# A recurrent scan with a mixture of experts beside it: GpSimd's row scatters and gathers are paced by the scan's state instead of its product, and ten scatters instead of five are unpaced

## The diff under test

Three places change. Both kinds of indirect DMA on POOL wait for `state` where they waited for `product`, with the same value: the wait is met when DVE has written the state with which a step begins, not when PE has finished that step's product. And UNPACED is 10 instead of 5, so that ten scatters wait for nothing of the scan, and each later one waits for a step that lies five earlier.

```diff
-        UNPACED = 5
+        UNPACED = 10
...
                             at = (q * 2 + j) - UNPACED
                             if at >= 0:
-                                pool.wait_ge(sem("product"), scan_turn(at))
+                                pool.wait_ge(sem("state"), scan_turn(at))
...
-                            pool.wait_ge(sem("product"), scan_turn((LATE_GATHERS if n >= NB // HALVES else GATHERS) + (q % Q) * 2 + j))
+                            pool.wait_ge(sem("state"), scan_turn((LATE_GATHERS if n >= NB // HALVES else GATHERS) + (q % Q) * 2 + j))
```

## The program it belongs to

```python
def step(state, bc):                       # the scan over T = 512 tokens, per batch row
    b_t, c_t = bc
    s = state @ A_bar + b_t
    s = _layernorm(s, ln_st_g, ln_st_b)
    return (s, c_t * s)
...
topw, topi = jax.lax.top_k(logits, K)      # K = 2 of E = 8 experts per token
topw = jax.nn.softmax(topw, axis=-1)
w_dense = jnp.sum(jax.nn.one_hot(topi, E, dtype=xn.dtype) * topw[..., None], axis=-2)
h = _gelu(jnp.einsum('bsd,edh->ebsh', xn, ew1) + eb1[:, None, None, :])
eo = jnp.einsum('ebsh,ehd->ebsd', h, ew2) + eb2[:, None, None, :]
moe_out = jnp.einsum('ebsd,bse->bsd', eo, w_dense)
...
x = x + s * g                              # s: the scan's branch, g: silu of the expert branch
```

## Where the time went without the edit

| | |
|---|---|
| median of 3 runs | 444.23 us |
| lowest, highest | 440.57, 444.43 us |
| the profiled execution: own time | 444.23 us |
| its span, first to last instruction | 442.4 us |
| busy: PE, DVE, ACT, POOL | 350.9, 298.0, 203.3, 149.4 us |
| mean granted TensorE clock | 0.883 of full speed |

### Profiler output for the unedited kernel

The page is one execution under the profiler, slowest core; times in us unless marked ns, Lnnn a source line. Parts: engine busy times, 40 slices in busy tenths (PEclk is TensorE's granted clock), DMA queues, the critical chain, the costliest instruction groups (busy, mean ns, idle before and its releaser), DMA issues.

```text
span 442.4 us, 11929 instructions
## 1 busy us (share of the span) xinstructions
PE 350.9 (79%) x4219; PEld 250.8 (57%) x4219; DVE 298.0 (67%) x1380; ACT 203.3 (46%) x577; POOL 149.4 (34%) x187
## 2 busy tenths in 40 slices
PE   1737979889999999898999798766789867778840
PEld 1727956665656577576686674655467423334630
DVE  3887349965777677777666364766857536576993
ACT  1125864113333266464575364577475433464210
POOL 5060000164655455550002452344000355551242
PEclk9967967796999999999999698899888969899655
DMA  8279000030111348578275576268034211110112
GB/s 269 61 226 329 13 0 0 3 144 31 42 42 42 107 149 291 183 258 281 93 255 181 170 225 203 95 207 268 26 120 152 60 43 44 38 44 20 49 51 96
DMA packets 52679, 54.34 MB, mean 123 GB/s; under 512 B 6648, under 2 KB 38559, under 8 KB 52639
## 3 DMA queue, kind: packets, MB, share of 16 engines
q1 hardware_dynamic: 37695, 38.21, 25.4%
q0 software_dynamic: 4096, 8.43, 6.9%
q10 hardware_dynamic: 10848, 7.25, 5.3%
HBM read 14.11 MB, written 16.56 MB: 69 GB/s over the span
## 4 chain that ended last, share of the span: by engine, by line
PE 52%; DVE 27%; ACT 9%; issue 7%; DMA 2%; another core or an unknown queue 1%; SPq 0%; DVEq 0%; ACTq 0%
PE bank L1082 16%; PE bank L1431 6%; PE bank L1440 5%; PE bank L364 5%; DVE xpad L1222 5%; DVE wT L974 3%; DVE ring L986 2%; PE bank L1404 2%; PE bank L1397 2%; ACT desk L1534 2%; PE bank L1413 2%; DVE late L986 1%; PE bank L1421 1%; ACT xpad L1265 1%; PE bank L423 1%
## 5 line engine op out<-in xcount | busy, mean ns | idle before, releaser
L1672 POOL DMA_INDIRECT pulls<-expert_rows,slots x64 | 61.0, 953 | 140.1 <-PE bank L1082 94.5
L1082 PE MATMUL bank<-Mrep,wT 32*32 32x64 f32 x2560 | 71.8, 227 | 32.7 <-DVE wT L974 25.1
L1082 PEld LDWEIGHTS bank<-Mrep,wT 32*32 32x32 f32 x2560 | 47.0, 108 | 86.2 <-issue 84.6
L1658 POOL DMA_INDIRECT sorted_rows<-late,slots x64 | 61.6, 962 | 58.0 <-PE bank L1082 48.7
L1534 ACT ACTIVATE desk<-bank,record 128x128 f32<-128x128 f32 x156 | 48.7, 363 | 50.4 <-PE bank L1431 42.6
L986 DVE SCALAR_TENSOR_TENSOR ring<-bank,Rho,Dv 128x64 f32<-128x64 f32 x124 | 35.2, 284 | 52.1 <-PE bank L1082 47.5
L1431 PE MATMUL bank<-desk,record 128*128 128x128 f32 x312 | 58.3, 312 | 1.3 <-DMA record<-experts 1.0
L1440 PE MATMUL bank<-record,desk 128*128 128x129 f32 x312 | 51.4, 289 | 9.2 <-ACT desk L1534 9.2
L364 PE MATMUL bank<-bias,ones 128*128 128x512 bf16 x165 | 52.3, 422 | 0.0
L1440 PEld LDWEIGHTS bank<-record,desk 128*128 128x128 f32 x312 | 43.5, 202 | 11.2 <-issue 10.9
L1431 PEld LDWEIGHTS bank<-desk,record 128*128 128x128 f32 x312 | 42.9, 199 | 9.2 <-issue 1.6
(11 more groups left out here) (318 smaller groups left out, 623.6 us busy)
## 6 DMA issues: line engine op xcount, KB each, us to landing
record<-experts SPq DMA_DIRECT2D x78, 290.5 KB
sorted_rows<-zero_rows SPq DMA_DIRECT2D x2, 2496.0 KB, 17.4
expert_rows<-rows_out ACTq DMA_DIRECT2D x12, 322.5 KB
desk<-sorted_rows SPq DMA_DIRECT2D x12, 320.0 KB
X<-in_L_attn_x ACTq DMA_DIRECT2D x4, 512.0 KB, 6.6
out<-experts SPq DMA_DIRECT2D x8, 256.0 KB, 2.1
expert_rows<-rows_out ACTq DMA_DIRECT2D x6, 193.5 KB
desk<-sorted_rows SPq DMA_DIRECT2D x6, 192.0 KB
```

The source lines that it names most:

```text
L1082: t = pe.matmul(psY[q], wT[q, 32 * c:32 * c + 32], Mrep[q, c, :], start=(c == 0), stop=(c == 1))
L1658: pool.indirect_dma_start(sorted_rows[h], bass.IndirectOffsetOnAxis(ap=slots[:, j, q:q + 1], axis=0), z_rows[:, q, :], None)\
L1672: pool.indirect_dma_start(pulls[:, n % 3, j, s, :], None, expert_rows[n // (NB // HALVES)], bass.IndirectOffsetOnAxis(ap=slots[:, j, q:q + ...
```

## Measured

Slower: a run takes 8.4% more time than it did.

The changed kernel takes 480.72 us (median of 4, 479.4 to 481.56) beside 444.15 us of the kernel before. The ratio is 1.0841, 95% interval 1.0779 to 1.0904: slower by 36.6 us. The profiled execution took 482.1 us with a span of 480.3 us, 37.9 us more than the span of before.

A forecast was written before the change was run, and what follows sets the result against it. It took the DVE-PE loop, held by POOL's indirect DMAs, as the bound. 8.9 + 8.6 - 1.1 + 5.0 + 8.6 - 1.3 + 2.5 + 5 = 36.2 us on 444.2 gave 480 us, range 462 to 497.

The forecast's parts named there:

- What bounds the kernel: DVE-PE loop, 95 to 407 us: POOL's indirect DMA delays the product's signal to DVE until 1.43 us behind its start.
- The wait on `state`: Paced steps: DMA starts 0.56 us behind L986 instead of 0.17, so a held step grows 0.39 us to 1.99.
- Round by round: Growth of paced steps: 8.9 us in round 0, 8.6 - 1.1 in 1, 5.0 in 2 and 3, 8.6 - 1.3 in 4.
- one bunch of 1.25: First gathers let go together, at n = 0 and n = 4: each group gets one more DMA, 2 x 1.25 = 2.5 us.
- UNPACED and round 0: Start of scan: ten unpaced scatters run to about 108 us, +5 us (2 to 8); 24 other steps of round 0, 8.9.
- The clock: TensorE's clock may be lower more often: left at nothing, up to 10 us in rounds 1 to 3, in the upper end.
- the hold belongs to the shared wait: Rival: lag comes from DVE and POOL both waiting for `product`; the change removes it, 430 us, chance 0.13.
- ACT's case: Round 0: ACT started at 111.78 behind a PE transpose ended at 111.74, 1.05 us into a scatter; not every signal held.
- scatters hold less than gathers: Rival: beside scatters the hold begins late in the DMA; rounds 0 and 1 gain 5 us, 459 us; 0.14 with a relative.
- The growing steps: All rounds: summed terms for longer paced steps, given as 27 us that fall out if the DMA's place is free.
- a shift of 0.28 us: Paced steps, lower bound: DMA starts only L986's own length later; with a front burst of 2 us, 18 us less.
- the 453 us: Whole kernel by the skill's rule that PE never waits: a DMA's place in the step is free, leaving 453 us.

The follow-up runs named there:

- e4: Kernel before with the 59 paced scatters of rounds 0 and 1 replaced by a POOL memset at the same wait: 433.27 us in one run, beside 443.17.
- e5: Kernel before with round 0's paced scatters as plain DMAs from SP and the second half's 32 as plain DMAs from POOL: 438.16 us, beside 447.47.
- e6: Kernel before with a POOL memset of growing length ahead of each gather of round 4, moving its DMA within the step: 451.29 us, beside 447.47.
- e7: Kernel before with the 32 gathers of the second half fetching 64 rows instead of 128: 447.62 us in one run, beside 447.47.
- e1: Kernel before with both waits on `state` and UNPACED = 5: 475.15 us beside 443.17, ratio 1.0774.
- e10: Changed kernel with more matmuls that compute nothing in round 0 (16 more keep_warm): 483.81 us in one run, beside 446.43 of the kernel before.
- e2: Kernel before with UNPACED = 10 alone, the waits still on `product`: 451.77 us, ratio 1.0133.
- e9: Kernel before with first gathers spread; round 1 scatters and round 4 gathers wait for PE's `tick` plus growing memsets instead of `product`: 460.87 us, beside 446.43.

## Looking back

### Why the prediction was right, and where a term was mis-sized

- **What bounds the kernel: right.** The signal of a product reaches DVE late beside an indirect DMA, and the lag counts from the DMA's start. e4 and e5 show that it is the indirect DMA, e6 and e7 that it ends 1.4 us behind its start for the starts and rows tried. In a row it does not: there each DMA adds some 1.5 us.
- **The wait on `state`: right.** POOL starts 0.56 us behind L986, as taken, and a calm step takes 1.94 to 1.98 us against a forecast of 1.99. The waits alone cost 32 us in e1 by the medians. The sum's terms for them were 8.9 + 8.6 + 5.0 + 8.6 - 1.3 + 2.5 = 32.3 us, but they count 24 and 22 paced steps in rounds 0 and 1, and e1 has 31 and 27; at the same 0.37 and 0.39 us per step the sum would be some 37 us, 5 too large.
- **Round by round.** Round 1 was put at 7.5 us and took 6.67. Its 21 steps from step 33 on grew from 1.76 to 2.07 us, by 0.31 instead of 0.39, and 1.55 us came at the boundary ahead of it (L979 5.33 us behind step 31, where it was 3.78), which the sum had at nothing. Rounds 2 and 3 were put at 5.0 and one bunch of 1.25 and took 3.37: the bunch cost 1.7 us (8.42 us for its two steps against 6.70), but other steps of this stretch had another rhythm; where two took 2.70 and 2.92 us before, they take 2.42 and 2.08, and the boundary of round 3 fell from 6.45 to 4.66 us. Round 4 was put at 8.6 - 1.3 + 1.25 = 8.55 and took 7.97.
- **UNPACED and round 0: mis-sized.** I had the scan creep on beside the burst at 2.7 us per step, with POOL's next waits met already, so that the burst would run to 108 us and L986 of step 5 stand 5 us late. This step of the prediction failed. In the trace the product of step 0 does not get through between the DMAs at all: it is held for the whole row, from 95.18 to 104.20 us, and the burst ends at the eleventh DMA. Step 5 stands 8.9 us late (114.66 against 105.81). Then every step of round 0 is paced, not 24: an ordinary step grew from 1.63 to 1.98 us, which is 31 x 0.345 = 10.7 us. Four long steps where there were two, one of them at a clock of 0.50, the lower level of 1.2 GHz, add the other 1.85 of the 12.55. In e1, with UNPACED = 5, round 0 took 62.27 us, so 9.5 us of the 12.55 come with the waits alone. In all 19.9 us where the sum had 13.9. That the total still came out within 2 us is in part luck: round 0 was too small by 6 us, and rounds 1 to 4 too large by 4.3 (22.3 against 18.0).
- **The clock: in part.** The prediction left it at nothing, with up to 10 us in rounds 1 to 3. There it fell little (1.00 to 0.95 in round 1, 0.91 to 0.90 in rounds 2 and 3), and these rounds took less than the sum. It fell in round 0 (0.94 to 0.81) and in round 4 (0.92 to 0.88), and e10 gives 1.4 us of round 0 back.
- **The rivals.** That the hold belongs to the shared wait is refuted three times: in the changed kernel nobody on POOL waits for `product` and the hold stays, and in e4 and e5 POOL does wait for it and there is none. ACT's case, on which this rival and the next leaned, is one of two kinds: ACT is held as well, in rows and beside single DMAs. That scatters hold less than gathers is refuted by round 0.
- **Two sums that do not come out.** The growing steps, 8.9 + 8.6 - 1.1 + 5.0 + 8.6 - 1.3, are 28.7 us and not 27, so that 452 us would remain without them. And a shift of 0.28 us takes 31.1 x 0.11 / 0.39 = 8.8 us off and a burst at 2 us takes 3, which makes the lower bound 468 us and not 462. Neither touches the forecast.
- The Trainium skill, "SBUF — State Buffer", section "Who interferes with whom", has it that PE never waits on anyone. PE did not wait here, but what it signalled did; the 453 us that a free place for the DMA would give are 28 us short of the measured 480.72, and the measurement decides.

### What to carry to other kernels

When one engine's short instruction paces a side stream into a tight loop of two others, ask at which point of the loop's step the stream's instruction starts, not only how often. Read the lag between a producer's end and its consumer's start, step by step, against the start of whatever a third engine does; a sum over the whole span hides it. And never let such DMAs start in a row inside the loop: a row held the loop until 2.2 to 3.1 us behind its last start, and spreading the kernel's two rows of gathers gave 1.1%, 1.3% with the fifth batch row moved as well.

### What the runs showed of the hardware that was not expected

- An indirect DMA started by POOL holds the signal of PE's product to DVE until 1.40 to 1.45 us behind its own start (e6), whether it moves 64 or 128 rows (e7). Signals of PE to ACT are held to the same point at places in rounds 1 to 3 of the changed kernel, but one passes at 1.09 us into a scatter in round 0 of the kernel before. A plain DMA of the same bytes from POOL (0.54 us) or from SP does not, nor does a memset of 0.85 us (e4, e5).
- DMAs in a row, 1.26 us apart, hold for longer, as if their holds were added up: 1.47 us for each of eleven (changed kernel), 1.46 for each of ten (e2), 1.52 for each of four. A product waited 9.0 us.
- A product that ends at most 0.34 us behind a gather's start is mostly taken 0.66 to 0.70 us behind that start, with a scatter mostly 1.40 us behind it (e9). What inside the chip holds the signal was not found; no run tells it.
